# Order of GpSimd's scatters and gathers in the edge stage of a graph network layer

**Profile.** How to read it: one execution, slowest core, us unless ns; L and a number is a source line. 1 busy time by engine, 2 the same in 40 slices (tenths; PEclk the granted TensorE clock), 3 DMA queues, 4 the chain that set the end, 5 groups by cost and what they waited for, 6 DMA issues and landing times.

```text
span 2359.7 us, 39665 instructions
## 1 busy us (share of the span) xinstructions
PE 2114.7 (90%) x9840; PEld 1595.4 (68%) x9840; DVE 2144.2 (91%) x7502; ACT 1544.9 (65%) x3065; POOL 1766.6 (75%) x1208
## 2 busy tenths in 40 slices
PE   3666655999999999999999999996999998999997
PEld 2455533777777777777777777774777776777775
DVE  6999984999999999999999999994999999999998
ACT  4777753666666666666666666665777666777664
POOL 3211123888888888888888888886999999999998
PEclk8655567999999999999999999998999999999999
DMA  9999998778877777777788887887799888999885
GB/s 384 422 424 416 413 392 337 123 124 124 124 124 124 125 123 125 124 124 125 123 125 122 125 123 124 124 123 130 246 297 305 290 292 280 296 302 294 296 291 183
DMA packets 141111, 517.19 MB, mean 219 GB/s; under 512 B 20248, under 2 KB 20764, under 8 KB 109904
## 3 DMA queue, kind: packets, MB, share of 16 engines
q0 software_dynamic: 90176, 257.89, 52.7%
q1 hardware_dynamic: 50832, 258.12, 31.7%
HBM read 258.94 MB, written 256.98 MB: 219 GB/s over the span
## 4 chain that ended last, share of the span: by engine, by line
DMA 48%; POOL 31%; issue 12%; DVE 6%; PE 1%; POOLq 1%; ACT 0%; DVEq 0%; ACTq 0%
DMA pre_gates<-pres,rows_u 33%; DMA pre_gates<-pres 15%; POOL pres L481 9%; POOL hs L525 4%; POOL pre_gates L495 4%; POOL g L535 3%; POOL hs L530 3%; POOL M L525 2%; POOL merge L535 2%; POOL M L530 2%; POOL more_results L535 2%; DVE gT_lo L973 1%; DVE g L999 1%; DVE g L994 1%; DVE psum L982 1%
## 5 line engine op out<-in xcount | busy, mean ns | idle before, releaser
L495 POOL DMA_INDIRECT pre_gates<-pres,rows_u x392 | 616.9, 1574 | 145.5 <-issue 120.1
L481 POOL DMA_INDIRECT pres<-in_x,gather_cols x392 | 387.6, 989 | 119.7 <-DMA pre_gates<-pres,rows_u 95.0
L1105 PE MATMUL psum<-Wh_hi,gT_hi 128*128 128x512 f32 (+1 forms) x782 | 325.6, 416 | 6.5 <-DVE g L1004 1.4
L1105 PE MATMUL psum<-M_hi,gT_hi 128*128 128x512 f32 x784 | 327.7, 418 | 0.0
L1107 PE MATMUL psum<-M_hi,gT_lo 128*128 128x512 f32 x784 | 311.6, 397 | 0.0
L1106 PE MATMUL psum<-M_lo,gT_hi 128*128 128x512 f32 x784 | 310.8, 396 | 0.0
L1107 PE MATMUL psum<-Wh_hi,gT_lo 128*128 128x512 f32 (+1 forms) x782 | 310.1, 397 | 0.0
L1106 PE MATMUL psum<-Wh_lo,gT_hi 128*128 128x512 f32 (+1 forms) x782 | 310.0, 396 | 0.0
L1067 PE MATMUL psum<-ident,hs 128*128 128x128 f32 (+1 forms) x782 | 184.0, 413 | 124.9 <-ACT hs L557 124.8
L621 ACT COPY pres<-psum 128x512 f32<-128x512 f32 x196 | 115.0, 587 | 253.2 <-DVE in_lo L855 253.2
L460 POOL DMA_DIRECT2D pre_gates<-pres x93 | 50.8, 547 | 294.4 <-DMA pre_gates<-pres 294.4
(11 more groups left out here) (177 smaller groups left out, 5590.6 us busy)
## 6 DMA issues: line engine op xcount, KB each, us to landing
pre_gates<-pres POOLq DMA_DIRECT2D x98, 1024.0 KB, 12.2
pres<-pre_gates SPq DMA_DIRECT2D x97, 1024.0 KB, 6.1
xs<-in_x SPq DMA_DIRECT2D x50, 512.0 KB, 7.8
out<-g SPq DMA_DIRECT2D x49, 512.0 KB, 7.0
xs<-in_x SPq DMA_DIRECT2D x24, 1024.0 KB, 9.2
pres<-in_x SPq DMA_DIRECT2D x24, 1024.0 KB, 9.2
Wx<-in_x SPq DMA_DIRECT2D x24, 512.0 KB, 7.7
out<-merge SPq DMA_DIRECT2D x24, 512.0 KB, 7.0
```

What stands on the lines that cost most here:

```text
L481: nc.gpsimd.indirect_dma_start(out=xg[d][t % SLOTS], out_offset=None, in_=x, in_offset=bass.IndirectOffsetOnAxis(ap=gather_cols[:, t, d:d ...
L495: nc.gpsimd.indirect_dma_start(out=pre, out_offset=bass.IndirectOffsetOnAxis(ap=rows_u[:, t % SLOTS, d:d + 1], axis=0), in_=pre_new[d][t % ...
L1105: mm(to, left_hi, right_hi, start=first, stop=False)
```

**Timings so far.**

- median of 3 runs: 2362.58 us
- profiled execution: 2361.37 us, span 2359.7 us
- edge stage, first to last start of a scatter: 401.1 to 1639.4 us
- busy share of the span: PE, DVE, ACT, POOL: 90%, 91%, 65%, 75%
- scatters (L495): 392, 616.9 us busy, mean 1574 ns
- gathers (L481): 392, 387.6 us busy, mean 989 ns
- software DMA queue: 52.7% of 16 engines' span

**Reference program.**

```python
h = relu(layernorm(x))                                # per row
h = (h - mean(h, 0)) * rsqrt(var(h, 0) + EPS) * gamma + beta
feat_in, feat_out = h @ W_in + b_in, h @ W_out + b_out
a_in  = segment_sum(feat_in[src]  * iw[:, None], dst, N)
a_out = segment_sum(feat_out[dst] * ow[:, None], src, N)
xi = concatenate((a_in, a_out), 1) @ W_x2i + b_x2i    # N x 512
hh = h @ W_h2h                                        # N x 512
i_i, i_n = split(xi, 2, 1); h_i, h_n = split(hh, 2, 1)
gate, new = sigmoid(i_i + h_i), tanh(i_n + h_n)
return x + new + gate * (h - new)
```

**Change tried.** In the loop over tiles the order "scatter IN, gather IN, scatter OUT, gather OUT" becomes "scatter IN, scatter OUT, gather IN, gather OUT". Instructions, buffers and waits are the same.

```diff
             for t in range(TILES):
                 for d in range(2):
                     scatter(t, d)
-                    if t + GATHERS_AHEAD < TILES:
+                if t + GATHERS_AHEAD < TILES:
+                    for d in range(2):
                         gather(t + GATHERS_AHEAD, d)
```

**Predicted.** GpSimd's issuing was taken to bound the edge stage: 2 x (1.58 + 0.30) + 2 x (0.99 + 0.30) = 6.34 us per tile in either order. So 0 us change was expected: 2362 us, range 2354 to 2373.

**After the run.** New time over old: 1.0072, so slower.

The kernel became slower: 2380.11 us as the median of four runs (2378.35 to 2381.16) against 2362.14 us in the four runs of before on the same terms. The ratio is 1.0072, with a 95% interval of 1.0056 to 1.0088. The profiled execution took 2381.16 us, its span 2379.5 us, 19.8 us above the span of before.

The account below looks back on a forecast made before the run.

Parts of the forecast that it names:

- What bounds the stage: In the edge stage GpSimd's issuing sets the pace, never idle longer than 0.30 or 0.31 us in steady state.
- The sum stays 6.34 us per tile: Edge stage, per tile: two scatters at 1.58 us, two gathers at 0.99 us, four 0.30 us pauses; 6.34 us unchanged.
- Only pauses of 0.30 us: Before each scatter or gather GpSimd idles 0.30 us; 377 spells before scatters, 118.5 us in all, are this bare pause.
- Over 1 us of slack to the landing: A scatter lands 4.8 us after issue (median; 5.3 at most), over 1 us before the next of its kind.
- The named way to slower: In DMA queues the second scatter lands over 1.5 us later; next OUT scatter waits 0.1 us per tile: about 2382 us.

**Why the prediction was wrong.**

The forecast was no change, 2362 us within 2354 to 2373. The kernel took 2380.11 us, a ratio of 1.0072. The main cause is that the same scatters cost GpSimd more busy time in the new order: 9.9 us more in all, and the gathers 1.0 us more, of the 15.6 us by which the edge stage grew.

- **What bounds the stage: right.** GpSimd's issuing of scatters and gathers sets the pace, and it still does: in the stretch from 700 to 950 us it was busy 201 us before and after, with three issues fewer. In the old order with scatters that overwrite, which take GpSimd 0.99 us each, the kernel took 2321.56 us.
- **"The sum stays 6.34 us per tile": wrong, and this is the step that failed.** The sum took a scatter's 1.58 us and a gather's 0.99 us as properties of the instruction. They depend on the order. In the alternating order the two scatters of a tile take 1.577 and 1.572 us. In the new order the one behind two gathers takes 1.620 us, and the one right behind it 1.580 us. The gathers' two durations mainly moved apart (1.011 and 0.973 us against 0.988 twice). So the issues of a tile sum to 5.184 us instead of 5.126, which over the 189 tiles that still issue gathers is 10.9 us. Together with the longer pauses below, scatters of one direction started 6.435 us apart on average instead of 6.353 (450 to 1560 us). That the order does this was shown by three more kernels. With the old order and a repeated gather behind each gather, no scatter beside another and the DMA engines at 0.65 instead of 0.79, scatters took 1.612 us on average against 1.574. With the scatter OUT of one tile right in front of the scatter IN of the next, the dear scatter changed from IN to OUT (1.626 us). And with a single gather between one pair of neighbouring scatters and the next, and three gathers behind that, a scatter behind one gather took 1.580 us and one behind three 1.615 us in the same run. With scatters that overwrite instead of adding, the issues of a tile differ by only 0.016 us between the two orders, so most of the extra cost appears with adding scatters alone; there GpSimd also waited in every tile, which was not separated.
- **"Only pauses of 0.30 us": right as to the ordinary pause, but rare longer ones were left out.** Over the same 189 tiles, idle time beyond the ordinary pause in front of scatters rose from 2.2 to 7.1 us. Of that, 5.5 us are seven pauses of 0.9 to 1.2 us in front of the second scatter, one every 100 issues. In the old order pauses of 0.34 to 0.55 us came every 68 issues or a multiple of that. The seven are no waits for a landing, which lay 2.04 us back when they ended; their cause stays open. All idle time in front of scatters, the tail included, grew by 4.5 us.
- **"Over 1 us of slack to the landing": too large, as a scatter starts 0.78 us after the landing that it waits for, and not at once.** This showed where the order let scatters of one direction come closer: in that kernel with a single gather between two pairs 180 scatters of the loop over these tiles started 0.78 us after such a landing and the kernel took 2453.87 us, and with neighbouring scatters in every other tile alone 88 started 0.82 us after it and the kernel took 2420.96 us. In the old order the slack was therefore 0.7 us at the median and 0.26 us at the least. In the changed kernel it still nearly sufficed.
- **The named way to slower, the second scatter queueing behind the first, landing over 1.5 us later and holding up the next: seen, but far smaller, and not the cause.** By the semaphore updates in the trace the OUT scatter landed 5.26 us after its issue at the median instead of 4.86, which is 0.40 us later. In the loop it held up the next OUT scatter four times, for 1.2 us in all. That the time named with this way, 2382 us, came near is luck.

How the order works inside GpSimd is not shown: a state of its program, or the transfers that the gathers just issued leave behind, would both fit the durations. Nor does the order of scatters and gathers settle a duration entirely: in the changed kernel the first of two neighbouring scatters took 1.614 us in even tiles and 1.626 us in odd ones, behind the same kinds of issues.

The Trainium skill, page "DMA: Bandwidth & Descriptors", section "Anatomy of one DMA — SWDGE (gpsimd) path", calls the making of descriptors a small and variable part of such a transfer's fixed cost. In this stage GpSimd is busy for 1.57 to 1.62 us with one adding scatter, about a third of the 4.8 us to its landing. If that is the making of descriptors, which no row splits further, it is not small here: with landings hidden it is the largest term of the period, and the measurement decides.

**What to carry to other kernels.**

Where one engine issues back to back, the duration of an issue is part of the order: read it for each predecessor, and take a shift of tens of nanoseconds times the number of issues as a term of the sum. Before a sum is called unchanged, look for stretches of the same trace in which the order already differs (a prologue, a tail). The slack before a wait is read from rows in which that wait ended last (here the start came 0.78 us after the landing), not from the landing time alone. And where two transfers now stand side by side, read the landing of each by itself.

**What the runs showed that was not expected.**

- A gather's issue depends on its predecessors too. The prologue of the kernel before already showed it: eight gathers in a row, the first behind a transfer of another kind.

```profile
103.90 1.05 POOL L481 DMA_INDIRECT pres<-in_x,gather_cols  x1 [0.47 <-issue]
105.25 0.99 POOL L481 DMA_INDIRECT pres<-in_x,gather_cols  x1 [0.30 <-issue]
106.54 0.95 POOL L481 DMA_INDIRECT pres<-in_x,gather_cols  x1 [0.31 <-issue]
107.80 0.95 POOL L481 DMA_INDIRECT pres<-in_x,gather_cols  x1 [0.30 <-issue]
```

- The tail of the kernel before, scatters alone, already showed both terms that the prediction had wrong: among scatters alone an issue takes 1.55 us instead of 1.57 or 1.58, and two scatters of one direction come 5.57 us apart (1609.03 to 1614.60) where the second waits for the landing of the first.

```profile
1609.03 1.55 POOL L495 DMA_INDIRECT pre_gates<-pres,rows_u  x1 [2.33 <-issue]
1610.89 1.55 POOL L495 DMA_INDIRECT pre_gates<-pres,rows_u  x1 [0.30 <-issue]
1614.60 1.54 POOL L495 DMA_INDIRECT pre_gates<-pres,rows_u  x1 [2.17 <-DMA pre_gates<-pres,rows_u]
```

- Adding costs GpSimd itself: a scatter that overwrites takes 0.99 us to issue, an adding one 1.57 us, and between 700 and 950 us the DMA share falls from 0.79 to 0.36. In both orders the kernel then takes about 2322 us, and the other engines set the pace.
